# Reordering the front of a six-layer Perceiver kernel: a load's semaphore, the order of TensorE's products, and GpSimd's splits

**Trace summary.** How to read it: one execution, slowest core, us unless ns; L and a number is a source line. 1 busy time by engine, 2 the same in 40 slices (tenths; PEclk the granted TensorE clock), 3 DMA queues, 4 the chain that set the end, 5 groups by cost and what they waited for, 6 DMA issues and landing times.

```text
span 307.5 us, 6036 instructions; the slowest of 8 cores (302.9 to 307.5 us)
## 1 busy us (share of the span) xinstructions
PE 262.0 (85%) x2290; PEld 175.9 (57%) x2290; DVE 232.8 (76%) x548; ACT 212.0 (69%) x441; POOL 138.8 (45%) x149
## 2 busy tenths in 40 slices
PE   3877779789969999899997879999999999967595
PEld 3753254344535554455555457778676777835495
DVE  3847149877789798988656889999898998574654
ACT  2066048349996999999755878998989899304342
POOL 2367408195983344535200036668657666600000
PEclk9989599899997999999999899999999999995589
DMA  6899710202322422230000050232123020000000
GB/s 125 224 275 242 299 68 4 67 0 78 129 69 70 124 83 69 68 119 19 2 0 3 0 206 11 94 104 65 40 106 102 9 98 0 2 0 2 0 3 6
DMA packets 7806, 22.97 MB, mean 75 GB/s; under 512 B 913, under 2 KB 2018, under 8 KB 7778
## 3 DMA queue, kind: packets, MB, share of 16 engines
q1 hardware_dynamic: 7778, 22.59, 24.1%
HBM read 22.56 MB, written 0.03 MB: 73 GB/s over the span
## 4 chain that ended last, share of the span: by engine, by line
PE 38%; ACT 27%; DVE 14%; SPq 6%; issue 5%; POOL 5%; DMA 4%; ACTq 0%; DVEq 0%; POOLq 0%
PE ps L410 32%; ACT arena L1343 16%; ACT arena L1509 6%; SPq L222 6%; PE ps L413 6%; DVE arena L825 5%; DMA b2n<-in_b 4%; ACT arena L1481 2%; DVE newton L830 2%; POOL arena L298 2%; DVE ps L825 1%; DVE unit_s L1214 1%; DVE x L833 1%; POOL arena L380 1%; POOL zat L298 1%
## 5 line engine op out<-in xcount | busy, mean ns | idle before, releaser
L410 PE MATMUL ps<-arena 128*128 128x512 f16 (+8 forms) x1200 | 147.6, 277 | 8.9 <-DVE arena L825 8.9
L1343 ACT ACTIVATE arena<-ps 128x512 f16<-128x512 f32 (+7 forms) x193 | 106.1, 571 | 39.6 <-PE ps L410 21.8
L410 PEld LDWEIGHTS ps<-arena 128*128 128x128 f16 (+3 forms) x1200 | 83.9, 104 | 58.1 <-DVE arena L825 13.8
L825 DVE TENSOR_TENSOR arena<-ps,arena 128x512 f16<-128x512 f32 (+3 forms) x155 | 101.7, 676 | 17.1 <-ACT arena L1343 15.4
L298 POOL TENSOR_TENSOR arena<-arena 128x512 f16<-128x512 f32 x56 | 65.1, 1175 | 24.9 <-ACT arena L1343 15.5
L298 POOL TENSOR_TENSOR arena<-wq_sb,arena 128x512 f16<-128x512 f32 x16 | 19.3, 1205 | 56.2 <-ACT wq_sb L1343 52.4
L1214 DVE TENSOR_REDUCE unit_s<-ps 128x1 f32<-128x512 f32 (+1 forms) x48 | 41.1, 865 | 0.9 <-PE ps L410 0.9
L413 PE MATMUL ps<-cst,arena 128*128 128x128 f32 x265 | 36.4, 280 | 2.5 <-ACT arena L1560 1.2
L413 PEld LDWEIGHTS ps<-cst,arena 128*128 128x128 f32 x265 | 31.4, 143 | 10.0 <-ACT arena L1560 1.4
L1509 ACT ACTIVATE arena<-ps,nmax 128x1024 f32<-128x1024 f32 x32 | 36.0, 1126 | 0.2 <-DVE nmax L830 0.2
L410 PE MATMUL ps<-arena,q_hh 128*128 128x512 f16 x64 | 24.7, 386 | 7.3 <-ACT arena L1509 7.2
(11 more groups left out here) (216 smaller groups left out, 281.2 us busy)
## 6 DMA issues: line engine op xcount, KB each, us to landing
arena<-in_w SPq DMA_DIRECT2D x16, 512.0 KB, 3.4
arena<-in_w SPq DMA_DIRECT2D x8, 768.0 KB, 4.6
arena<-in_ctxT SPq DMA_DIRECT2D x4, 512.0 KB, 12.2
arena<-in_Wkv SPq DMA_DIRECT2D x2, 512.0 KB, 12.1
arena<-in_Wkv SPq DMA_DIRECT2D x1, 1024.0 KB, 14.6
arena<-in_k_w SPq DMA_DIRECT2D x1, 512.0 KB, 8.9
arena<-in_v_wT SPq DMA_DIRECT2D x1, 512.0 KB, 9.5
wq_sb<-in_Wq SPq DMA_DIRECT2D x1, 512.0 KB, 9.5
```

The costliest lines, as they stand in the source:

```text
L410: return pe.matmul(o, lhsT, rhs, start=start, stop=stop, **k)
L825: return dve.tensor_tensor(o, a, b, op)
L1343: return act.activation(o, i, ACT.Copy, scale=scale)
```

**Timings so far.**

- time, median of 3 runs: 310.94 us (309.61 to 320.31)
- profiled execution: 309.37 us
- its span, slowest core (core 1): 307.5 us
- spans of the other cores: 302.9 to 307.3 us
- TensorE busy: 262.0 us (85%)
- VectorE busy: 232.8 us (76%)
- ScalarE busy: 212.0 us (69%)
- GpSimd busy: 138.8 us (45%)
- granted TensorE clock by core: 0.939 to 0.955

**Reference program.**

```python
def reference(x, ctx_2048, mask_BxS2_if0, ...):     # x (4,128,128), ctx (4,2048,256)
    # L0 xattn: depool the first 128 columns of the context's patches by an exponential
    #   scan, plus rmsnorm(x) @ W_in + b_in; residual
    # L0 attn: gate picks 2 of 8 experts a token, each with its own K and V; causal
    #   linear attention with q, k = (a @ fm1) * (a @ fm2); rms norm by head; @ o_w
    # L0 ffn: 16 experts, top 4 by distance to keys; gelu(y @ w1 + b1) @ w2 + b2,
    #   weighted by the router
    # L1 xattn: 16 heads of 64, queries from x, keys and values ctx @ Wkv (2048 rows)
    # L1 attn: 16 heads of 8 over the 128 tokens
    # L1 ffn: 8 experts, top 2; (silu(y @ w1) * (y @ w3)) @ w2
    # every layer: x = x + layer(layernorm(x))
    return x
```

**Change tried.**

- SyncE: the load of b2 moves behind the first two expert weights and counts on `ld_x3`; that of o_wT counts on `ld_wk`. `ld_v1` then carries v_wT alone.
- GpSimd: both remaining context splits come ahead of the first expert's; the second expert's split waits for z1, the split of wk for y_lo instead of y.
- TensorE: the s0 product comes ahead of all four folds; a fill moves from ahead of the transposes of `sel` to behind them; the scores come ahead of the selected values; the transpose of the router's weights moves from expert 1 to 2, the b2 product to 3.
- VectorE and ScalarE: fills, context copies and the addition of b2 move to match; the first expert's addition reads xs[2] directly.

```diff
@@ -263,12 +263,12 @@
...
             load(sp, "ld_v1", v_wT, v_wT_in)
-            load(sp, "ld_v1", o_wT_nat, o_wT_in)
+            load(sp, "ld_wk", o_wT_nat, o_wT_in)
             load(sp, "ld_wk", wk_nat, Wkv[:, :, 0:1024])
             load(sp, "ld_wv1", wv_nat[:, :, 512:1024], Wkv[:, :, 1536:2048])
-            load(sp, "ld_v1", b2n[0:E2, :], b2)
             for e in range(2):
                 sp.dma_start(w0_nat[e % 2], w0[e]).then_inc(sem(f"w0_{e % 2}"), 16)
+            load(sp, "ld_x3", b2n[0:E2, :], b2)
             load(sp, "ld_x3", wq_sb[:], Wq)
...
@@ -354,11 +354,12 @@
...
 
+            low_cT(2)
+            low_cT(3)
             split_w0(0)
-            low_cT(2)
+            pool.wait_ge(sem("z1_ready"), 1)
             split_w0(1)
-            low_cT(3)
-            pool.wait_ge(sem("y_ready"), 3)
+            pool.wait_ge(sem("y_lo"), 1)
             pool.wait_ge(sem("wk_hi"), 1)
...
@@ -494,19 +495,15 @@
...
             turn_y(0)
-            pe.wait_ge(sem("ld_mk"), ndma["ld_mk"])
-            fold_k(0)
-            fold_k(1)
-
-
             pe.wait_ge(sem("s0_in"), 2)
...
             mm(o, wt0, u0, start=False).then_inc(sem("s0_ps"), 1)
-            fold_k(2)
-            fold_k(3)
+            pe.wait_ge(sem("ld_mk"), ndma["ld_mk"])
+            for i in range(4):
+                fold_k(i)
 
...
@@ -526,11 +523,11 @@
...
 
-            fill(1)
             pe.wait_ge(sem("w_ready"), 2)
...
             last.then_inc(sem("rT_ps"), 1)
+            fill(1)
             pe.wait_ge(sem("diag_ready"), 2)
...
@@ -542,6 +539,14 @@
...
             last.then_inc(sem("g_ps"), 1)
+            pe.wait_ge(sem("qbd_ready"), 2)
+            pe.wait_ge(sem("kS_ready"), 1)
+            for s in range(K1):
+                for g in range(2):
+                    if (s, g) == (0, 1):
+                        pe.wait_ge(sem("v_lo"), 1)
+                    rh, rl = (q[:, 4 * g:4 * g + 4, :].rearrange("p a b -> p (a b)") for q in (qbd_hi, qbd_lo))
+                    mm3(bank(2 * s + g), kS_hi[:, s, :], kS_lo[:, s, :], rh, rl).then_inc(sem("sc1_ps"), 1)
             pe.wait_ge(sem("v_lo"), 2)
...
@@ -549,12 +554,6 @@
...
             last.then_inc(sem("vS_ps"), 1)
-            pe.wait_ge(sem("qbd_ready"), 2)
-            pe.wait_ge(sem("kS_ready"), 1)
-            for s in range(K1):
-                for g in range(2):
-                    rh, rl = (q[:, 4 * g:4 * g + 4, :].rearrange("p a b -> p (a b)") for q in (qbd_hi, qbd_lo))
-                    mm3(bank(2 * s + g), kS_hi[:, s, :], kS_lo[:, s, :], rh, rl).then_inc(sem("sc1_ps"), 1)
             fill(2)
...
@@ -598,7 +597,7 @@
...
                 if e >= 2:
-                    pe.wait_ge(sem("acc0_ready"), e - 1)
+                    pe.wait_ge(sem("acc0_ready"), e - 1 if e != 3 else 3)
                 pe.wait_ge(sem("h2_ready"), e + 1)
...
@@ -611,13 +610,15 @@
...
                     up0(e)
-                if e == 1:
+                fill(n_fill - n_fill // 3)
+                if e == 2:
 
                     pe.wait_ge(sem("w_ready"), 3)
+                    pe.wait_ge(sem("acc0_ready"), 1)
                     tr(ps[0:E2, 2, 384:512], wgt[:]).then_inc(sem("rT_ps"), 1)
-                fill(n_fill - n_fill // 3)
-                if e == 1:
+                if e == 3:
                     pe.wait_ge(sem("rT_ready"), 2)
+                    pe.wait_ge(sem("ld_x3"), ndma["ld_x3"])
                     mm(bank(3, 128, D), rT_sb[0:E2, 0:S], b2n[0:E2, :]).then_inc(sem("b2_ps"), 1)
...
@@ -1095,15 +1096,15 @@
...
             ins.then_inc(sem("diag_ready"), 1)
-            fill(1)
-            dve.wait_ge(sem("g_ps"), 1)
-            tt(gmask, bank(5, 256, 256).rearrange("p (s q) -> p s q", s=K1), bc(causal, 1, K1), ALU.mult)\
-                .then_inc(sem("g_ready"), 1)
             for i in range(2):
...
                     .then_inc(sem("v_lo"), 1)
+            fill(1)
+            dve.wait_ge(sem("g_ps"), 1)
+            tt(gmask, bank(5, 256, 256).rearrange("p (s q) -> p s q", s=K1), bc(causal, 1, K1), ALU.mult)\
+                .then_inc(sem("g_ready"), 1)
             fill(1)
...
@@ -1159,19 +1160,21 @@
...
             for e in range(E2 + 1):
-                if e == 1:
-                    dve.wait_ge(sem("rT_ps"), 2)
-                    dve.tensor_copy(rT_sb[0:E2, 0:S], ps[0:E2, 2, 384:512]).then_inc(sem("rT_ready"), 1)
-                    dve.wait_ge(sem("b2_ps"), 1)
-                    step(tt(acc[:], xs[2][:], bank(3, 128, D), ALU.add))
                 if e < E2:
                     h2_low(e)
+                if e == 3:
+                    dve.wait_ge(sem("b2_ps"), 1)
+                    dve.wait_ge(sem("acc0_ready"), 2)
+                    step(tt(acc[:], acc[:], bank(3, 128, D), ALU.add))
                 if e >= 1:
...
                         dve.wait_ge(sem("acc0_ready"), e - 1)
-                    stt(acc[:], bank(2 + (e - 1) % 2, 0, D), wgt[:, e - 1:e], acc[:], ALU.mult, ALU.add)\
-                        .then_inc(sem("acc0_ready"), 1)
+                    stt(acc[:], bank(2 + (e - 1) % 2, 0, D), wgt[:, e - 1:e], (acc if e >= 2 else xs[2])[:], ALU.mult,
+                        ALU.add).then_inc(sem("acc0_ready"), 1)
+                if e == 2:
+                    dve.wait_ge(sem("rT_ps"), 2)
+                    dve.tensor_copy(rT_sb[0:E2, 0:S], ps[0:E2, 2, 384:512]).then_inc(sem("rT_ready"), 1)
                 if e < E2:
...
@@ -1431,6 +1434,7 @@
...
             kn_high(2)
+            cT_high(2)
             kn_high(3)
...
@@ -1438,30 +1442,33 @@
...
             copy(rT_sb[0:E1, :], ps[0:E1, 3, 0:3 * S]).then_inc(sem("rT_ready"), 1)
-            fill(1)
             for i in range(2):
...
                     .then_inc(sem("v_hi"), 1)
+            fill(1)
             act.wait_ge(sem("kS_ps"), 1)
...
             fill(1)
+            cT_high(3)
+
+            def am_high(b):
+                act.wait_ge(sem("am_ready"), b + 1)
+                copy(am_hi[b // 2][:, 4 * (b % 2):4 * (b % 2) + 4, :], bank(b).rearrange("p (h q) -> p h q", h=4))\
+                    .then_inc(sem("am_hi"), 1)
+
+            for b in range(3):
+                am_high(b)
             act.wait_ge(sem("vS_ps"), 1)
...
             ins.then_inc(sem("vS_ready"), 1)
-            cT_high(2)
-            for b in range(4):
-                act.wait_ge(sem("am_ready"), b + 1)
-                copy(am_hi[b // 2][:, 4 * (b % 2):4 * (b % 2) + 4, :], bank(b).rearrange("p (h q) -> p h q", h=4))\
-                    .then_inc(sem("am_hi"), 1)
+            am_high(3)
             fill(2)
-            cT_high(3)
-            act.wait_ge(sem("ld_wk"), 16)
+            act.wait_ge(sem("ld_wk"), ndma["ld_wk"])
             copy(wk_hi, wk_nat).then_inc(sem("wk_hi"), 1)
-            act.wait_ge(sem("ld_v1"), ndma["ld_v1"])
             act.activation(o_wT, o_wT_nat, ACT.Copy, scale=cols[:, C_NORM:C_NORM + 1]).then_inc(sem("o_wT_ready"), 1)
...
```

**Forecast.** One dependent chain paces the first 90 us, no engine full. Core 1 gains 4.3 + 2 + 2 + 0.5 + 0.5 - 0.3 = 9 us, core 4 about 4: span near 299 us, plus 2 to 3 and late-load risk: 303.0 us, 299.5 to 308.0.

**After the run.** New time over old: 0.957, so faster.

| | before | after |
|---|---|---|
| time, median | 312.37 us (4 runs) | 297.93 us (4 runs) |
| ratio after to before | | 0.957 (95% interval 0.952 to 0.962) |
| profiled execution | 309.37 us | 297.29 us |
| its span, slowest core | 307.5 us | 295.2 us |
| spans of all cores | 302.9 to 307.5 us | 292.4 to 295.2 us |

A forecast was written before the change was run, and what follows sets the result against it.

The forecast's parts named there:

- a late load on another core: At the end of the sum: another core may still meet one, so 303 us from a span near 299 us.
- The main cause of the gain: TensorE's value product, freed of b2n: slow cores regain 4.3 us wait and about 2 us matmuls, core 4 only 1.4 us.
- all that is common to the cores: Front, every core: scores 2 us, s0 block 0.5 us, POOL's pieces 0.5 us, less 0.3 us for b2's addition.
- Scores ahead of the selected values: TensorE before o1: 1.71 us wait and about 1.9 us matmuls leave the score path; credited 2 us, not 3.6 us.
- The s0 block ahead of the folds: TensorE, early front: gives at most 0.5 us, since the folds come back on the same engine.
- GpSimd's pieces out of the z1 chain: z1 chain, where a step took 1.08 us: net 0.5 us, as the second split runs beside the next layernorm.
- b2's addition at the fourth expert: In the mixture of experts: the moved addition costs 0.3 us.
- GpSimd's row of splits: Paces the mixture up to wn at 87.3 us; should move forward with the front though wk_lo starts later.
- The way to slower: POOL, waiting for y_lo, falls 3.5 us behind and holds every later expert, losing the front's gain: about 314 us.

**Why the forecast was too small.**

The forecast was 303.0 us, 299.5 to 308.0 us; the median of the changed kernel's four executions is 297.93 us. The direction was right, the size was not, and the time lies outside the range. The forecast put the slow cores' spans at 299 us; the slowest took 295.2 us. It put the time 2 to 3 us above the span, which took 2.1 us, and kept a reserve for a late load on another core, which did not come.

**The main cause of the gain, and it was named.** The value product waited on a semaphore that also counted b2n, a small load that it does not use and that was issued behind 1.6 MB of others. It waited 1.39 to 4.84 us on the eight cores, and on five of them ran behind that at a low clock, 3.1 to 3.8 us instead of 1.98 us. With that load alone put back, the changed kernel's cores take 301.2 us in the mean instead of 294.2 us, and the one undisturbed time is 306.96 us; with that load alone moved, the old kernel's cores fall from 305.9 to 299.9 us. So 6 to 7 us of the 11.7 us of mean span are this wait and what it cost the clock. The forecast had 6 us for the slowest core, core 1, and 1.4 us for core 4; the mechanism held. Its sizes by core can't be judged, as one core's span differs from one execution to the next, that of core 1 from 299.6 to 308.9 us in the old kernel.

**The step that failed: all that is common to the cores.** The forecast summed it to 2 + 0.5 + 0.5 - 0.3 = 2.7 us, and in it the clock stood at nothing: it was counted for the value product alone. From the old kernel with the load moved to the changed kernel the mean span falls by 299.9 - 294.2 = 5.7 us. In the profiled execution of each it is 6.3 us (300.0 to 293.7 us), which the traces divide so, in the mean of eight cores, in us:

| | old kernel, load moved | changed | shorter by |
|---|---|---|---|
| start to value product | 29.69 | 28.88 | 0.81 |
| value product to reduction of o1 | 17.56 | 14.53 | 3.03 |
| reduction of o1 to z1 | 4.47 | 2.98 | 1.49 |
| z1 to y_lo | 6.45 | 6.28 | 0.17 |
| y_lo to wn | 22.61 | 22.87 | -0.26 |
| behind wn | 219.24 | 218.17 | 1.07 |

Against this, the terms:

- Scores ahead of the selected values, with the wait of 1.71 us for the low part of v gone, credited with 2 us: about right, 0.7 + 1.1 us. With the selected values alone ahead again, the stretch from the value product to o1 is 15.25 us instead of 14.53 us, 0.7 us. The wait there is 0.61 us, not 1.71 us: 1.1 us from the moved fills and the earlier low part. (That variant's mean span is 2.0 us longer, but 0.6 us of it stood ahead of the part and 1.1 us came behind wn.)
- Left out in that same stretch was the clock: behind the 1.71 us wait the block of 72 matmuls took 9.6 to 9.7 us on six of eight cores with the load moved, and 8.00 us on two; behind 0.61 us it took 7.98 us on all six cores that can be compared. That is 1.2 us in the mean.
- The s0 block ahead of the folds, at most 0.5 us, since the folds come back on the same engine. As a move of work the step was right: the key products even start 0.7 us later than in the kernel before. It left out the clock. The folds fill the 1.1 to 2.1 us in which TensorE stood before the turn of y; behind that idle time the key products ran at a low granted clock (0.58 in 24 to 28 us of one core) and took 5.1 to 5.3 us instead of 3.6 us, on seven of eight cores before and five of eight with two folds put back, on none of the changed kernel. Part of the loss only moved: the s0 product and the folds now take 5.5 to 6.3 us, at a granted clock of 0.50 in 18 to 22 us of one core, where 4.1 us were enough on a core of the kernel before that had the full clock there. What is left is 0.8 us at the value product, and 0.6 us by the variant with two folds put back. The Trainium skill, "TensorE: Matmul & The Clock Gate", in its part on the HAM clock gate, states that the throttled state is the default and that activity releases it. By that rule the trace of the changed kernel agrees, 3.6 us behind a busy stretch on all eight cores.
- GpSimd's pieces out of the z1 chain, net 0.5 us: o1 to z1 is 1.5 us shorter, and the later split of wk gives back 0.4 us between y_lo and wn. The forecast read one core's trace, where one step took 1.08 us. But how much of the z1 chain GpSimd covers differs by core: with GpSimd's old order put back it depends on when the first expert's weights land, the stretch from o1 to z1 took 3.0 us on one core and 6.2 us on another, behind which the clock cost the latter 1.4 us more. The mean span was 2.6 us longer, but the metric takes the worst core: 302.46 us, 4.8 us more. The gain was also thought to be lost in part beside the next layernorm, where the second split now runs; from z1 to y_lo the changed kernel takes 6.3 us on every core, and before it was 6.3 us on five cores and 7.5 to 7.6 us on the three whose fills ran at a low clock. No such loss is there. The Trainium skill, "SBUF — State Buffer", in "Who interferes with whom", calls the ports that VectorE and GpSimd share an exclusive lock, so that whoever comes second stands until the other has finished; the steps of 0.17 us that take 1.08 us beside subtractions of 1.1 us each fit it.
- b2's addition at the fourth expert, a loss of 0.3 us: put back to the second, the stretch from y_lo to wn takes 23.0 us against 22.9 us. It costs nothing that can be seen.
- Behind wn, where the forecast had nothing: 1.1 us, and 1.5 us from the kernel before. There the 24 matmuls behind an idle time of 2.3 to 2.5 us took 5.10 us before on seven of eight cores and 4.86 us on one, and 3.43 us on all eight now. The idle time is nearly the same, and in five of the six experiments some cores took 4.9 us or more and others 3.43 us; why is open.

So the clock makes up most of the 3.6 us that the 2.7 us lack in these executions: 1.2 us in the block with the scores, most of the 1.1 us behind wn, 0.2 us in the fills behind z1, and 0.3 us more than forecast ahead of the value product. GpSimd's pieces give another half us, and the 0.3 us of b2's addition was not lost.

**The parts and their sum.** Undone one at a time, the parts lengthen the mean span by 7.0 + 1.6 + 2.0 + 2.6 + 0.6 = 13.8 us, against 11.7 us for all. In the profiled executions 0.4 to 1.4 us of each lies behind wn, 5.3 us together, where the whole change gained 1.5 us. So what a single part measures contains a loss that any of them can bring back, and the small ones are less than their spans say.

**What was right in the sum of the end.** GpSimd's row of splits was to move forward with the front although wk's split waits for y_lo; it did, y_lo and wn both by 10.0 us. The way to slower, 3.5 us of delay in that row, did not come.

**Not tried.** The moves of the fills behind the transposes and of VectorE's low part of v ahead of its fill were in every variant of the changed kernel. That the wait of 0.61 us instead of 1.71 us, and the full clock behind it, are theirs is read from two traces and not from a run that undoes them alone.

**What to carry to other kernels.**

A semaphore that counts several loads makes its waiter wait for the last of them: give each waiter what it needs, and look at the DMA named as releaser, which need not be an operand. An idle time is not only its own length; look at the matmuls behind it, and fill it with work that is due anyway. Size what a helper engine costs a short chain over all cores, since it can depend on when a load lands there, and the slowest core is the metric. And read what a part is worth from the stretch in which it acts, not from the span alone: here 0.4 to 1.4 us of each part's span came from a place far behind it.

**What the runs showed of the hardware that was not expected.**

- The same idle time did not always cost the clock. With two of the four folds put ahead of the s0 product again, TensorE idled 1.38 us ahead of the turn of y on five of the cores; behind it the key products took 5.3 us on three of them and 3.6 us on two. The spans divide in the same way, 296.4 us or more against 294.9 us or less. With the b2n load alone moved in the kernel before, a wait of 1.71 us had 72 matmuls behind it that took 9.6 to 9.7 us on six cores and 8.0 us on two.
- GpSimd's subtraction, 1.1 us, made a VectorE step of 0.17 us take 1.08 us and two dependent products of 0.37 us together take 2.11 us, so that the stretch from the reduction of o1 to z1 grew from 3.0 to 6.2 us on one core; VectorE's operations that read PSUM and SBUF beside the same subtractions took 0.69 us as ever.
- The load of v_wT, 512 KB issued in the same place in every variant of the changed kernel, had landed before its product was due, 27.8 to 29.8 us, on all cores of the changed kernel, but only at 31.8 us on one core of the variant with the b2 product at the second expert (2.17 us of wait): it is the next load that the front can come to wait for.
